# Cross-attention over a tuned schedule: normalised rows earlier, output turns in the narrow banks, maximum rows first in the queue

## The chip, the cores and the metric

The kernel runs on one core of a Trainium2 chip. The metric is the device time of one execution in microseconds, and a kernel is told by the median of its runs. One further execution was recorded by the hardware profiler; its rows are what this text reads.

## The reference

Four batches of 512 tokens (256 columns) attend to 1024 context tokens each with 16 heads of 16 columns; behind it stands a second block with its own attention and eight experts. Only the first part is touched by the change:

```python
xn = (x - mean(x)) / sqrt(var(x) + 1e-5)          # x: 4 x 512 x 256
query, key_, value = heads(xn @ w_q.T), heads(ctx @ w_k.T), heads(ctx @ w_v.T)
query, key_ = rope(query), rope(key_)
scores = einsum('bhqd,bhkd->bhqk', query, key_) / sqrt(16)
attn = softmax(where(mask == 0, -10000, scores))
x = x + merge(einsum('bhqk,bhkd->bhqd', attn, value)) @ w_o.T
```

The second block takes this x, runs layernorm, a small attention, a router and the two best of eight experts, and adds its result.

## The kernel before

**Tiling.** A head's scores are made key by query, so that the weighted sum over the keys is a matmul. The softmax needs a maximum for each query before that, so the scores are made twice: once query by key, only to take the maximum (`max`), and once key by query with the negative maximum as two more rows of the query operand (`score`). Four heads of one batch are a quad, so there are 16 quads (`QUADS`), four to a batch. A quad has 8 groups, one for each 128 keys: 128 groups in all, g0 to g127. Batch b is being attended to in groups 32b to 32b+31.

**One group on each engine.** TensorE makes four scores (L940), the weighted sums of the group before (L955) and two maxima of the next quad (L902, two matmuls each). ScalarE takes the exponential of each score (L608). VectorE reduces each maximum out of PSUM (L748). After the last maximum of a quad VectorE makes the negative maxima and splits them in two pieces (`nm`: L752, L756, L758), TensorE turns them (`mxt`, L907), ScalarE copies them to `mxp`, and SyncE sends them into the query operand (`load_max_rows`, L379). The first score of the quad waits for that transfer. `mxt` of quad q stands 3 groups ahead of the quad's first score.

**Jobs between the groups.** `timed` gives the other work a time in groups and is sorted; each group's jobs stand behind its scores. For the next batch t = b+1 these are `xn` (VectorE normalises the rows, four TENSOR_SCALARs at L700), `xT` (TensorE turns them at L889, ScalarE makes the high piece, VectorE the low one at L726), `q`, `v`, and for batch b+2 `c` and `k`, and `rope`, which GpSimd works through in about eight instructions (L448 to L462). For the batch at hand there are `out` (a quad's sums are turned, L912, and VectorE divides them, L767 and L769), `oT` and `oP` (projection, added to x by VectorE). Every engine runs its own share of this one order, strictly in order, and waits on semaphores.

**Banks.** `narrow` is a ring of three PSUM banks that `in_ring` jobs take in turn: scores, q, k, v, mxt. `wide` is two double banks for all else, maxima among it. A matmul waits until its bank's user before was emptied: by ScalarE for a score, by VectorE for a maximum.

**SyncE's queue** is written by hand and waits in order. For batch b of the loop: the context, maximum rows of quad 4b+1, keys of unit 2t and the stores of `rope`, maximum rows of 4b+2, queries of 2t and more context, queries and keys of unit 2t+1, maximum rows of 4b+3, stores of `rope` for batch t+1 part 0, maximum rows of 4b+4, stores of part 1. A unit is the stacked operand of two quads.

Of the kernel before, what the change touches and what calls it, by code (L numbers as in the profile page):

```python
# [11 lines left out]
ALU = mybir.AluOpType  # L12
# [32 lines left out]
def attention_order():  # L45


    def maxes(quad):
        return [("max", quad, hp, qt, kh) for hp in range(2) for qt in range(QT) for kh in range(2)] + [("nm", quad), ("mxt", quad)]

    before = [("rate", 0), ("xn", 0), ("w", "q"), ("c", 0, 1), ("w", "k"), ("mask", 0), ("xT", 0), ("k", 0, 1, 0), ("k", 0, 1, 1), ("rope", 0, 1), ("c", 0, 0),
              ("q", 0, 0), ("q", 0, 1), ("rope", 0, 2), ("k", 0, 0, 0), ("k", 0, 0, 1), ("rope", 0, 0), ("w", "v"), ("w", "o")]
    before += [("v", 0, g, n) for g in range(2) for n in range(2)]
    before += [("rate", 1), ("c", 1, 0), ("k", 1, 0, 0), ("k", 1, 0, 1), ("rope", 1, 0), ("c", 1, 1)] + maxes(0)
    before += [*maxes(1)[:2], ("k", 1, 1, 0), *maxes(1)[2:AHEAD], ("k", 1, 1, 1), ("rope", 1, 1)]

    timed = []
    for b in range(B):
        g, t = 32 * b, b + 1
        if t < B:  # L60
            timed += [(g, ("xn", t)), (g + 0.5, ("xT", t))]
            timed += [(g + x, ("q", t, n // 2, n % 2)) for n, x in enumerate((3, 4, 6, 7))] + [(g + 7.5, ("rope", t, 2))]
            timed += [(g + 13.2 + n, ("v", t, n // 4, n // 2 % 2, n % 2)) for n in range(8)]
        if t + 1 < B:
            timed += [(g + 16.5, ("c", t + 1, 0)), (g + 20.5, ("c", t + 1, 1))]
            timed += [(g + 21.2 + n, ("k", t + 1, n // 4, n // 2 % 2, n % 2)) for n in range(8)] + [(g + 24.5, ("rope", t + 1, 0)), (g + 28.5, ("rope", t + 1, 1))]
        if b > 0:
            timed += [(g + 2.2, ("oT", b - 1))] + [(g + x, ("oP", b - 1, n // 2, n % 2)) for n, x in enumerate((8, 10, 11, 12))]
    for quad in range(QUADS - 1):
        timed.append((8 * quad + 9.1, ("out", quad)))  # L70
    timed += [(GROUPS - 12.8, ("oT0", B - 1)), (GROUPS - 9.5, ("oP0", B - 1))]
    for quad in range(1, QUADS):
        first, last = max(8 * (quad - 1) - LEAD, 0), 8 * quad - LEAD
        todo = maxes(quad)[AHEAD if quad == 1 else 0:]
        timed += [(first + (last - first) * n / (len(todo) - 2), j) for n, j in enumerate(todo[:-2])] + [(last - 0.01, todo[-2]), (last + 0.1, todo[-1])]
    timed.sort(key=lambda x: x[0])
    late = 1 + max(int(t) for t, j in timed if j[0] in ("max", "nm", "mxt"))

    def steps_of(g):

        here = [j for t, j in timed if int(t) == g]
        tops, rest = [[j for j in here if (j[0] == "max") == is_max] for is_max in (True, False)]
        if g >= late:
            return [("job", ("pair", g)), ("score", 4 * g + 2), ("score", 4 * g + 3), ("weigh", g - 1)] + [("job", j) for j in rest]
        steps = [("score", 4 * g)] + [("job", j) for j in tops[:1]] + [("score", 4 * g + 1)] + [("weigh", g - 1)] * (g > 0)
        steps += [("score", 4 * g + 2)] + [("job", j) for j in tops[1:2]] + [("score", 4 * g + 3)]
        return steps + [("job", j) for j in tops[2:] + rest]

    steps = [steps_of(g) for g in range(GROUPS)]
    after = [("moments", 0), ("warm", GROUPS), ("out", QUADS - 1), ("warm", GROUPS + 1), ("oT1", B - 1), ("warm", GROUPS + 2), ("oP1", B - 1, 0), ("tile0", 0), ("oP1", B - 1, 1), ("warm", GROUPS + 3)]  # L90
    after += [("root0", 0), ("again0", 0), ("root0", 1), ("rates0", 0)]
    order = before + [j for now in steps for what, j in now if what == "job"] + after
    index = {j: n for n, j in enumerate(order)}
    assert len(index) == len(order)
    for b in range(1, B):
        assert index[("xT", b - 1)] < index[("xn", b)] and index[final(order, "q", b - 1)] < index[("xT", b)]
        assert all(index[final(order, "v", b - 1, g)] < index[("c", b, g)] for g in range(2))
        assert b < 2 or index[final(order, "oP", b - 2)] < index.get(("oT", b - 1), index.get(("oT0", b - 1)))
    return order, index, before, steps, after
# [7 lines left out]
def cross_attention(nc, ctx, io, xt, wide, narrow, values, ident, mv1, rates, split_dram, list_dram):  # L107
# [71 lines left out]
    def turned_by_dve(j):  # L179
        return ("rope", j[1], 2 if j[0] == "q" else j[2]) in BY_DVE  # L180
# [24 lines left out]
    pe_no, act_no, dve_no, pool_no = counted(on_pe), counted(on_act), counted(on_dve), counted(on_pool)  # L205

    def in_ring(j):
        return j[0] in ("q", "k", "v", "mxt", "score")

    ring = [j for j in before if in_ring(j)]  # L210
    for now in group_steps:
# [17 lines left out]
    def by_act(j):  # L229
        return act_done, act_no[j]  # L230

    def by_dve(j):
        return dve_done, dve_no[j]
# [17 lines left out]
    def columns(h):  # L251

        return slice(D * h[0], D * h[0] + D) if h else slice(0, 512)
# [7 lines left out]
    def emptied(j):  # L261

        if j[0] == "score":
            return exp_done, j[1] + 1
        if j[0] == "pair":
            return exp_done, 4 * j[1] + 2
        return by_act(j) if in_ring(j) and not (j[0] in ("q", "k") and turned_by_dve(j)) else by_dve(j)

    def slot_emptied(j):

# [37 lines left out]
    def _(sp):  # L308
# [105 lines left out]
        for b in range(B):  # L414
# [11 lines left out]
                load_queries(2 * t)  # L426
            if t + 1 < B:
                load_context(t + 1, 1)
            if t < B:
                load_queries(2 * t + 1)  # L430
                load_keys(2 * t + 1)
            load_max_rows(4 * b + 3)
            if t + 1 < B:
                store_turned(t + 1, 0)
            if t < B:
                load_max_rows(4 * b + 4)
            if t + 1 < B:
                store_turned(t + 1, 1)

    def turn(engine, step, settle, b, part):  # L440
# [208 lines left out]
    def _(dve):  # L649
# [32 lines left out]
        for j in order:  # L682
# [76 lines left out]
            elif kind == "out":  # L759
# [3 lines left out]
                    dve.wait_ge(*by_pe(("oT", b - 1)))  # L763
                if j[1] > 0:
                    dve.wait_ge(*by_dve(("out", j[1] - 1)))
                o = slot[:, 0, :].rearrange("p (q h e) -> p q h e", q=QT, e=32)
                step(nc.vector.reciprocal(rec[:, :].rearrange("p (q h e) -> p q h e", q=QT, e=1), o[:, :, :, DK:DK + 1]))  # L767
                settle()
                last = nc.vector.tensor_tensor(attn[:, :, first:first + 64].rearrange("p q (h d) -> p q h d", d=DK), o[:, :, :, 0:DK],  # L769
# [2 lines left out]
            elif kind == "oP":  # L772
                b, n, i = j[1:]
                xb = xt[:, QT * b + 2 * n + i, :]
                last = nc.vector.tensor_tensor(xb, slot[:, 0, columns((i,))], xb, ALU.add)
            elif kind == "oP1":
                b, n = j[1:]
                xb = xt[:, QT * b + 2 * n:QT * b + 2 * n + 2, :]
# [30 lines left out]
    def _(pe):  # L809
# [31 lines left out]
        def project(j):  # L841
# [12 lines left out]
                return last  # L854
            b, n, i = j[1:]
            t = 2 * n + i
            return product(slot[:, 0, columns((i,))], transposed("oT", slice(P * t, P * t + P)), weight("o"))

        def part(slot, k, t, a, c):

# [9 lines left out]
        def job(j):  # L870
# [37 lines left out]
                                               mh[j[1] % 2][:, qt, :, :, :].rearrange("p i l h -> p (i l h)").bitcast(F32), ident[:, :])  # L908
            elif kind == "out":
                pe.wait_ge(outT_set, j[1] + 1)  # L910
                for qt in range(QT):
                    last = nc.tensor.transpose(slot[:, 0, P * qt:P * qt + P], outT[:, P * qt:P * qt + P], ident[:, :])  # L912
            elif kind in ("oP0", "oP1"):
                k, of = int(kind[2]), ("oT" + kind[2], j[1])
                pe.wait_ge(*by_act(of))
# [998 lines left out]
```

## Time and profile before

| | us |
|---|---|
| median of 3 runs | 824.01 |
| lowest and highest | 822.96, 824.92 |
| the profiled execution | 820.34 |
| its span, first to last instruction | 818.5 |
| TensorE busy in the span | 702.6 |
| VectorE / ScalarE / GpSimd busy | 572.7 / 490.5 / 356.1 |

The first block fills the time from 0 to about 540 us, and its groups run from 92 us on. A row of the timeline gives start, duration, engine, line and operation, output<-inputs with shapes, and in brackets how long the engine had been idle and who released it. "x4" marks a merged run of four instructions, whose duration is that of the whole run.

### The profile page before, as it was taken

What the parts mean: (1) busy time and instruction counts of PE and PEld (TensorE: products, weight loads), DVE (VectorE), ACT (ScalarE), POOL (GpSimd) and SP (SyncE); (2) the same over time, 40 slices, a digit from 0 to 9 for tenths busy, and PEclk for the clock granted to TensorE, in tenths of its full rate; (3) what the DMA queues carried; (4) which work ended last, traced back from release to release, by engine and by line L of the source; (5) the groups of instructions that cost most, each with busy time, mean ns of one, the idle gap of its engine ahead of it and who ended that gap; (6) DMA issues with size and microseconds to landing.
All of it is one profiled execution on the core that took longest, in us unless ns stands there. A gap on an engine that the chain in (4) does not pass through costs nothing. (4 is left out here: it accounts for less than half of the span.)

```text
span 818.5 us, 13501 instructions
## 1 busy us (share of the span) xinstructions
PE 702.6 (86%) x4402; PEld 427.2 (52%) x4402; DVE 572.7 (70%) x930; ACT 490.5 (60%) x968; POOL 356.1 (44%) x262
## 2 busy tenths in 40 slices
PE   3246599989699999699999999988978879999996
PEld 2142333434244444244433343366667779899986
DVE  5949778768777778787788877247997515555553
ACT  2010277767476777476877767856755127766773
POOL 4964515118504129325559880000025722544434
PEclk9675699999899999899999999999999789999999
DMA  9576257764656764214958770029925645623221
GB/s 261 188 229 167 87 164 234 210 206 130 189 172 235 184 205 148 78 69 151 283 204 277 271 261 38 1 89 339 357 48 131 263 107 136 118 33 42 33 33 20
DMA packets 59719, 130.73 MB, mean 160 GB/s; under 512 B 8868, under 2 KB 26308, under 8 KB 58196
## 3 DMA queue, kind: packets, MB, share of 16 engines
q1 hardware_dynamic: 33364, 72.86, 27.9%
q0 software_dynamic: 16848, 35.95, 17.2%
q10 hardware_dynamic: 9440, 21.06, 8.6%
q8 instruction: 38, 0.62, 0.3%
q14 instruction: 29, 0.24, 0.1%
HBM read 80.80 MB, written 69.39 MB: 184 GB/s over the span
## 5 line engine op out<-in xcount | busy, mean ns | idle before, releaser
L748 DVE TENSOR_REDUCE mx<-wide 128x2 f32<-128x1024 f32 x256 | 308.2, 1223 | 86.2 <-PE wide L902 85.4
L608 ACT ACTIVATE probs<-narrow 128x512 f32<-128x512 f32 x492 | 267.6, 599 | 90.3 <-PE narrow L940 87.8
L940 PE MATMUL narrow<-qst,kst 51*128 51x512 f32 x492 | 188.0, 451 | 8.0 <-DMA qst<-mxp 6.2
L902 PE MATMUL wide<-kst,qst 49*128 49x512 f32 x512 | 174.7, 479 | 18.9 <-DMA kst<-k_pieces 9.6
L940 PEld LDWEIGHTS narrow<-qst,kst 51*128 51x128 f32 x492 | 79.6, 187 | 139.5 <-ACT probs L608 66.5
L955 PE MATMUL values<-probs,vaug 128*17 128x512 f32 x1024 | 137.6, 610 | 1.4 <-ACT probs L608 0.8
L1705 POOL DMA_INDIRECT out<-res,token x39 | 60.9, 1561 | 94.4 <-DMA out<-res,token 62.0
L902 PEld LDWEIGHTS wide<-kst,qst 49*128 49x128 f32 x512 | 71.0, 195 | 38.6 <-DVE mx L748 26.0
L453 POOL TENSOR_TENSOR turn_b<-turn_a,tab 128x1024 f32<-128x1024 f32 x10 | 24.1, 2408 | 77.9 <-ACT turn_a L602 77.4
L1237 POOL DMA_DIRECT2D out<-xt x4 | 5.5, 1378 | 114.8 <-DVE xt L1432 114.8
L1730 ACT ACTIVATE h_hi<-narrow 128x512 fp32r<-128x512 f32 x39 | 23.3, 599 | 42.0 <-PE narrow L1810 40.9
L1756 DVE TENSOR_TENSOR h_lo<-narrow,h_hi 128x512 fp32r<-128x512 f32 x39 | 27.0, 692 | 23.2 <-ACT h_hi L1730 23.2
L955 PEld LDWEIGHTS values<-probs,vaug 128*17 128x17 f32 x1024 | 17.1, 95 | 46.8 <-issue 26.2
L1244 POOL DMA_INDIRECT list_rows<-lists,rows_to x32 | 32.3, 1009 | 17.2 <-issue 8.5
L448 POOL TENSOR_SCALAR keep<-keep 128x512 f32<-128x512 int32 x7 | 14.5, 2076 | 55.2 <-ACT turn_a L602 44.4
L1752 DVE TENSOR_TENSOR y_lo<-y_full,y_hi 128x256 fp32r<-128x256 f32 x39 | 16.6, 426 | 31.2 <-ACT y_hi L1717 31.2
L1716 ACT ACTIVATE y_full<-wide,lncol 128x128 f32<-128x128 f32 x78 | 35.8, 459 | 2.2 <-PE wide L1787 2.2
L889 PE MATMUL wide<-ident,xn 128*128 128x128 f32 x32 | 7.8, 424 | 34.2 <-DVE xn L700 20.6
L1717 ACT ACTIVATE y_hi<-wide,lncol 128x128 fp32r<-128x128 f32 x78 | 36.3, 466 | 0.0
L496 POOL CAST c_hi<-craw 128x1024 fp32r<-128x1024 f32 x6 | 6.5, 1079 | 63.6 <-PE narrow L816 59.4
L816 PE MATMUL narrow<-wv_hi,c_hi 128*128 128x256 f32 x64 | 16.0, 332 | 15.5 <-POOL wv_lo L465 15.5
L1801 PE MATMUL wide<-w_hi,y_hi 128*128 x78 | 28.5, 446 | 0.0
(283 smaller groups left out, 1363.9 us busy)
## 6 DMA issues: line engine op xcount, KB each, us to landing
list_rows<-in_w ACTq DMA_DIRECT2D x56, 342.0 KB, 4.8
kst<-k_pieces SPq DMA_DIRECT2D x14, 784.0 KB
k_pieces<-turn_a SPq DMA_DIRECT2D x16, 512.0 KB, 4.6
w_hi<-w_hi SPq DMA_DIRECT2D x16, 512.0 KB, 10.8
w_lo<-w_lo SPq DMA_DIRECT2D x16, 512.0 KB, 11.7
turn_a<-in_w POOLq DMA_DIRECT2D x11, 512.0 KB, 5.6
w_hi<-turn_b POOLq DMA_DIRECT2D x11, 512.0 KB, 3.0
w_lo<-turn_a POOLq DMA_DIRECT2D x11, 512.0 KB, 4.7
```

Of the source, the lines that this page charges most:

```text
L453: step(engine.tensor_tensor(z[:, :, :], a[:, :, :], cos, ALU.mult))
L608: nc.scalar.activation(probs[:, n % NP, :], score_bank(n), ACT.Exp, scale=DK ** -0.5).then_inc(exp_done, 1)
L748: last = nc.vector.tensor_reduce(mx[quad % 2][:, qt, :, hp, kh], slot[:, :, :], axis=AX.X, op=ALU.max)
L902: last = nc.tensor.matmul(slot[:, i, :], qst[u % 3][r:r + R_MAX, h, P * qt:P * qt + P], kst[u % 3][r:r + R_MAX, h, 512 * kh:512 * kh + 512 ...
L940: nc.tensor.matmul(score_bank(n), kst[u % 3][r:r + R_ALL, h, P * kt:P * kt + P], qst[u % 3][r:r + R_ALL, h, :], start=True, stop=True).the ...
L955: last = nc.tensor.matmul(values[32 * hq:32 * hq + DK + 1, :], vaug[b % 2][:, kt, h, :], probs[:, (4 * g + hq) % NP, :], start=kt == 0, st ...
L1244: pool.indirect_dma_start(list_dram, bass.IndirectOffsetOnAxis(rows_to[:, j, i, s:s + 1], 0), lists[j][:, i, s, :].bitcast(U32), None).the ...
L1705: pool.indirect_dma_start(out, bass.IndirectOffsetOnAxis(token[:, n:n + 1], 0), res[n % PIECES][:, :], None, bounds_check=TOKENS - 1, oob_ ...
L1716: nc.scalar.activation(yT[n % 2][:, k, :], y_banks[n % 2][:, k, :], ACT.Identity, **affine)
L1717: last = nc.scalar.activation(yT_hi[n % 2][:, k, :], y_banks[n % 2][:, k, :], ACT.Identity, **affine)
L1756: nc.vector.tensor_tensor(hT_lo[n % 2][:, :, :], h_banks[n % 2], hT_hi[n % 2][:, :, :].bitcast(F32), ALU.subtract).then_inc(h_lo_set, 1)
L1801: last = nc.tensor.matmul(up_banks[n % 2], a[n % 2][:, k, :], w[:, bass.ds(e, 1), k, :].rearrange("p e n -> p (e n)"), start=(i, k) == (0, ...
```

## The change

Five edits. (1) `xn` of batch t moves from group 32b to 32b-3.5, so for batches 2 and 3 it stands in g28 and g60, ahead of `nm`; for batch 1 it stays in g0, since there is nothing before. (2) For batch 1 alone `xT` moves from g0 to g2, and the first two `q` from g3 and g4 to g4 and g5. (3) `out` of all quads but the last and every `oP` take a bank of the narrow ring instead of a wide one. (4) SyncE sends the maximum rows of quad 4b+3 ahead of the queries and keys of unit 2t+1. (5) It sends those of quad 4b+4 ahead of the stores of part 0.

```diff
-            timed += [(g, ("xn", t)), (g + 0.5, ("xT", t))]
-            timed += [(g + x, ("q", t, n // 2, n % 2)) for n, x in enumerate((3, 4, 6, 7))] + [(g + 7.5, ("rope", t, 2))]
+            timed += [(max(g - 3.5, 0), ("xn", t)), (g + (0.5 if b else 2.5), ("xT", t))]
+            timed += [(g + x, ("q", t, n // 2, n % 2)) for n, x in enumerate((3, 4, 6, 7) if b else (4, 5, 6, 7))] + [(g + 7.5, ("rope", t, 2))]
...
-        return j[0] in ("q", "k", "v", "mxt", "score")
+        return j[0] in ("q", "k", "v", "mxt", "score", "oP") or j[0] == "out" and j[1] < QUADS - 1
+
+    def emptied_by_act(j):
+        return j[0] in ("v", "mxt") or j[0] in ("q", "k") and not turned_by_dve(j)
...
+            load_max_rows(4 * b + 3)
             if t < B:
                 load_queries(2 * t + 1)
                 load_keys(2 * t + 1)
-            load_max_rows(4 * b + 3)
+                load_max_rows(4 * b + 4)
             if t + 1 < B:
                 store_turned(t + 1, 0)
-            if t < B:
-                load_max_rows(4 * b + 4)
-            if t + 1 < B:
                 store_turned(t + 1, 1)
...
-                last = nc.vector.tensor_tensor(xb, slot[:, 0, columns((i,))], xb, ALU.add)
+                last = nc.vector.tensor_tensor(xb, slot[:, columns((i,))], xb, ALU.add)
```

VectorE around g28 to g33 before: `nm` of quad 4, eight maxima, then the four `xn` of batch 2 and the low piece of `xT`, the turn of quad 3's output behind it.

```order
L748 TENSOR_REDUCE mx<-wide 128x2 x6
L752 TENSOR_REDUCE nm<-mx 128x16
L756 CAST mh<-nm 128x8x2
L758 TENSOR_TENSOR mh<-nm,mh 128x8x2
L748 TENSOR_REDUCE mx<-wide 128x2 x8
L700 TENSOR_SCALAR xn<-xt,mv,rstd 128x256 x4
L726 TENSOR_TENSOR xT_lo<-wide,xT_hi 128x1024
L748 TENSOR_REDUCE mx<-wide 128x2 x2
L767 RECIPROCAL rec<-wide 128x16
```

The same place in the changed kernel, whose lines are numbered one or two higher.

```order
L749 TENSOR_REDUCE mx<-wide 128x2 x6
L701 TENSOR_SCALAR xn<-xt,mv,rstd 128x256 x4
L753 TENSOR_REDUCE nm<-mx 128x16
L757 CAST mh<-nm 128x8x2
L759 TENSOR_TENSOR mh<-nm,mh 128x8x2
L749 TENSOR_REDUCE mx<-wide 128x2 x8
L727 TENSOR_TENSOR xT_lo<-wide,xT_hi 128x1024
L749 TENSOR_REDUCE mx<-wide 128x2 x2
L768 RECIPROCAL rec<-narrow 128x16
```

The four `xn` moved from behind the eight maxima to ahead of `nm`, and the output's division now reads a narrow bank.

SyncE's queue in the first turn of its loop (b = 0) before, from the queries of unit 2 to the stores of batch 2's keys: L355 and L368 load queries and keys, L379 the maximum rows, L336 stores.

```order
L355 DMA qst<-q_pieces 48x2048 x2
L318 DMA craw<-in_ctxT 128x2x512
L355 DMA qst<-q_pieces 48x2048 x2
L368 DMA kst<-k_pieces 49x4096 x2
L379 DMA qst<-mxp 2x2x512 x2
L336 DMA k_pieces<-turn_a 128x2x512
L336 DMA k_pieces<-turn_b 128x2x512
L336 DMA k_pieces<-turn_a 128x2x512
L379 DMA qst<-mxp 2x2x512 x2
```

And in the changed kernel.

```order
L358 DMA qst<-q_pieces 48x2048 x2
L321 DMA craw<-in_ctxT 128x2x512
L382 DMA qst<-mxp 2x2x512 x2
L358 DMA qst<-q_pieces 48x2048 x2
L371 DMA kst<-k_pieces 49x4096 x2
L382 DMA qst<-mxp 2x2x512 x2
L339 DMA k_pieces<-turn_a 128x2x512
L339 DMA k_pieces<-turn_b 128x2x512
```

The maximum rows of quad 3 moved ahead of unit 3's queries and keys, those of quad 4 ahead of the stores.

## Rows read from the trace of the kernel before

**Rows 1.** Who waited for whom, TensorE, whole span: total us, times, longest.
```profile
PE wide L889 <- DVE xn L700: 20.6, 3, 8.2
PE narrow L940 <- DMA qst<-mxp: 6.2, 4, 2.5
```

**Rows 2.** Timeline of TensorE: start, us, row, [idle before <-releaser]; every gap used below.
```profile
101.30 1.94 PE L889 MATMUL wide<-ident,xn 128*128 128x128 f32 x8 [8.16 <-DVE xn L700]
...
132.93 0.50 PE L902 MATMUL wide<-kst,qst 49*128 49x512 f32 x2 [0.30 <-DVE mx L748]
...
180.50 0.72 PE L940 MATMUL narrow<-qst,kst 51*128 51x512 f32 x1 [2.51 <-DMA qst<-mxp]
...
202.10 0.60 PE L907 MATMUL narrow<-ident,mh 128*8 128x128 f32 x4 [1.17 <-DVE mh L758]
...
209.06 0.50 PE L940 MATMUL narrow<-qst,kst 51*128 51x512 f32 x1 [0.86 <-DMA qst<-mxp]
...
217.37 1.94 PE L889 MATMUL wide<-ident,xn 128*128 128x128 f32 x8 [5.92 <-DVE xn L700]
...
222.88 0.66 PE L912 MATMUL wide<-ident,outT 128*128 128x128 f32 x4 [0.22 <-DVE mx L748]
...
336.18 1.94 PE L889 MATMUL wide<-ident,xn 128*128 128x128 f32 x8 [6.53 <-DVE xn L700]
...
498.54 0.51 PE L902 MATMUL wide<-kst,qst 49*128 49x512 f32 x2 [0.31 <-DVE mx L748]
```

**Rows 3.** Stretches: span, busy PE, PEld, DVE, ACT, POOL, granted clock, DMA share, GB/s.
```profile
180.60:184.00 3.40, 3.40 (x14) 0.99 (x16) 1.23 (x1) 1.52 (x3) 0.00 (x0) 0.50 0.25 93
184.00:187.40 3.40, 3.40 (x26) 1.50 (x22) 2.45 (x2) 2.72 (x6) 1.57 (x1) 1.00 0.17 26
217.40:221.60 4.20, 4.20 (x20) 2.16 (x20) 1.13 (x1) 2.00 (x3) 0.00 (x0) 0.50 0.96 346
```

**Rows 4.** Timeline of VectorE: the normalising, the last maxima of g28, and `nm`.
```profile
94.32 6.83 DVE L700 TENSOR_SCALAR xn<-xt,mv,rstd 128x256 f32<-128x256 f32 x4
...
168.46 0.57 DVE L756 CAST mh<-nm 128x16 fp32r<-128x16 f32 x1
...
197.77 1.23 DVE L748 TENSOR_REDUCE mx<-wide 128x2 f32<-128x1024 f32 x1 [0.41 <-PE wide L902]
199.03 0.19 DVE L752 TENSOR_REDUCE nm<-mx 128x16 f32<-128x32 f32 x1
199.25 2.13 DVE L756 CAST mh<-nm 128x16 fp32r<-128x16 f32 x1
201.42 0.54 DVE L758 TENSOR_TENSOR mh<-nm,mh 128x16 fp32r<-128x16 f32 x1
```

**Rows 5.** Timeline of GpSimd at the same times.
```profile
167.97 1.04 POOL L496 CAST c_hi<-craw 128x1024 fp32r<-128x1024 f32 x1 [9.63 <-PE narrow L816]
...
198.97 2.38 POOL L462 TENSOR_TENSOR turn_b<-turn_b,turn_a 128x1024 fp32r<-128x1024 f32 x1
201.32 1.94 POOL L448 TENSOR_SCALAR keep<-keep 128x512 f32<-128x512 int32 x1
203.34 2.38 POOL L450 TENSOR_TENSOR turn_a<-turn_a,keep 128x1024 f32<-128x1024 f32 x1
```

**Rows 6.** Timeline of SyncE's queue: when transfers are issued.
```profile
160.47 0.76 SPq L368 DMA_DIRECT2D kst<-k_pieces  x2
171.51 1.38 SPq L379 DMA_DIRECT2D qst<-mxp  x2
```

**Rows 7.** Timeline in g32: ScalarE's and VectorE's pieces of `xT`.
```profile
219.34 1.02 ACT L602 ACTIVATE xT_hi<-wide 128x1024 fp32r<-128x1024 f32 x1 [6.92 <-PE wide L889]
...
220.47 1.23 DVE L726 TENSOR_TENSOR xT_lo<-wide,xT_hi 128x1024 fp32r<-128x1024 f32 x1 [3.25 <-PE wide L902]
```

**Rows 8.** Timeline of VectorE and TensorE behind quad 1's output turn.
```profile
158.28 0.42 DVE L769 TENSOR_TENSOR attn<-wide,rec 128x256 f32<-128x256 f32 x1
...
158.48 0.40 PE L940 MATMUL narrow<-qst,kst 51*128 51x512 f32 x1
```

More of the change, by code:

```diff
@@ L266, in emptied @@
             return exp_done, 4 * j[1] + 2
-        return by_act(j) if in_ring(j) and not (j[0] in ("q", "k") and turned_by_dve(j)) else by_dve(j)
+        return by_act(j) if emptied_by_act(j) else by_dve(j)
     def slot_emptied(j):
@@ L765, in _ @@
                     dve.wait_ge(*by_dve(("out", j[1] - 1)))
-                o = slot[:, 0, :].rearrange("p (q h e) -> p q h e", q=QT, e=32)
+                o = (slot if in_ring(j) else slot[:, 0, :]).rearrange("p (q h e) -> p q h e", q=QT, e=32)
                 step(nc.vector.reciprocal(rec[:, :].rearrange("p (q h e) -> p q h e", q=QT, e=1), o[:, :, :, DK:DK + 1]))
@@ L856, in project @@
             t = 2 * n + i
-            return product(slot[:, 0, columns((i,))], transposed("oT", slice(P * t, P * t + P)), weight("o"))
+            return product(slot[:, columns((i,))], transposed("oT", slice(P * t, P * t + P)), weight("o"))
         def part(slot, k, t, a, c):
@@ L910, in job @@
                 pe.wait_ge(outT_set, j[1] + 1)
+                bank = slot if in_ring(j) else slot[:, 0, :]
                 for qt in range(QT):
-                    last = nc.tensor.transpose(slot[:, 0, P * qt:P * qt + P], outT[:, P * qt:P * qt + P], ident[:, :])
+                    last = nc.tensor.transpose(bank[:, P * qt:P * qt + P], outT[:, P * qt:P * qt + P], ident[:, :])
             elif kind in ("oP0", "oP1"):
```

## The prediction

> **What bounds the kernel now.** I read the busy times first (the table above): TensorE is busy 702.6 of 818.5 us, so the time is TensorE's work plus its gaps. The list of who waited for whom [rows 1] names the gaps that the change aims at: 20.6 us for the normalised rows in three waits, 6.2 us for maximum rows in four. The timeline of TensorE [rows 2] puts them in their places: 8.16 us in g0, 5.92 us in g32, 6.53 us in g64; 2.51 us ahead of quad 3's first score and 0.86 us ahead of quad 4's; about 0.3 us behind output turns. Outside these a group takes about 2.65 us of unbroken matmuls, while its two maxima cost VectorE twice 1.23 us [rows 4], less a small overlap. So TensorE bounds the groups and VectorE has only about 0.3 us spare in each: whatever it does besides maxima is soon TensorE's wait.
>
> A long gap costs twice. In 180.6 to 184.0, which begins with the end of the 2.51 us gap, the granted clock is 0.50, that is 1.2 instead of 2.4 GHz, and 14 matmuls run where the next 3.4 us hold 26 [rows 3]. That is some 1.6 us lost. Behind the 5.92 us gap the clock is 0.50 for 4.2 us [rows 3], half of which, 2.1 us, is lost. The 1.17 and 0.86 us gaps are followed by rows at the usual 0.50 us for a score, so they cost only themselves.
>
> **Where the new place of xn is expensive.** Four normalising instructions took 6.83 us in g0 [rows 4], and TensorE waited for four more through 5.92 us in g32. Why so long? Look at `nm` in g28: a CAST of 16 elements took 2.13 us, from 199.25 to 201.38, and GpSimd's L462 ran from 198.97 to 201.35 [rows 4, 5]. In 168.46 the same CAST took 0.57 us and ended at 169.03, GpSimd's L496 at 169.01. So these VectorE instructions stand still until GpSimd's instruction under way has ended. With 6.83 us for four `xn`, each of them paid one GpSimd instruction of `rope`.
>
> In g32 `xn` met only the tail of `rope`. In g28 it meets its middle: L462 from 198.97, L448 from 201.32, L450 from 203.34 and further ones of 2.4 us [rows 5]. The last maximum of g28 ends at 199.00. Now `xn` x4, `nm`, CAST and TENSOR_TENSOR follow. If each waits one GpSimd instruction out: xn ends at 201.5, 203.5, 206.0, 208.5, the CAST at 211.0, `mh` complete at 211.2 instead of 201.96, a delay of 9.2 us. If the first `xn` starts just ahead of L462 (the two are 0.03 us apart), the chain is one instruction shorter: 6.7 us. If the last TENSOR_TENSOR also loses its race, up to 10.5. I take 8.0, between the first two.
>
> `mxt` waits for `mh`, and behind `mxt` in TensorE's order stand all scores. So TensorE's gap in g29 grows from 1.17 to about 9.2 us, and as after the other long gaps 2.1 us go to the clock. Cost: 8.0 + 2.1 = 10.1 us, twice (g29 and g61): **+20.2**.
>
> **What goes in g32 and g64.** TensorE had reached `xT` at 211.45 and ended quad 3's turn at 223.54 [rows 2], 12.1 us. With `xn` ready, the same work takes 0.97 us for `xT` (half of the 1.94 at the low clock), 3.1 us for a group and the turn, and a new wait: the bank of `xT` is free only after ScalarE's copy of 1.02 us, queued behind exponentials, and VectorE's low piece of 1.23 us [rows 7], some 1.1 us more than the work between covers. With 0.6 us for the bank waits that follow because VectorE is behind, that makes 5.8. I take off 12.1 - 5.8 = 6.3 in g32 and, with its longer gap, 6.9 in g64: **-13.2**. Net for the two sites: +7.0, with ends +4.4 and +12.0 for delays of 6.7 and 10.5.
>
> **Batch 1.** `xn` stays in g0 and blocks VectorE until 101.15 as before, but TensorE now does g1 in the meantime, 2.6 us of work, and then waits for a wide bank: VectorE is still in `xn`, and must empty one maximum after it. It stands from about 95.9 to 102.4. The turn in g2 then costs its wait of about a microsecond and the clock stays low as before. **-1.0**, between 0 and -2.6.
>
> **Maximum rows.** Quad 3's rows were issued at 171.51, and the score that needs them began at 180.50 [rows 2, 6]. Ahead of them in the queue were the queries and keys of unit 3, the keys issued from 160.47 on [rows 6]. With these behind, the 2.51 us go, and the 1.6 us of low clock with them. The waits of 6.2 us in all leave 2.8 for quads 7 and 11, where the same order stood: -2.8. Quad 4's 0.86 us goes too, its rows being sent ahead of the stores and TensorE being slower just then. Sum **-7.8**. The other bound is 0: something else in the queue, such as the context, could hold the rows as long. Against it speaks that the 8 KB of rows took 9 us for no other visible reason. Who waits for the transfers moved behind? The keys of unit 3 are first needed for quad 6's maxima, g37, 16 groups or 42 us after `mxt` of quad 3, and they took at most 20 us, from 160.47 to the end of the wait behind them: hidden. Quad 12's rows are now behind unit 7's keys and have 8 groups, 21 us; there it may be short by up to 2 us. I take 0. The stores of part 0 come some 15 us later and are read a batch later.
>
> **Narrow banks.** Eight waits of about 0.30 us stood behind turns without a `v` or `k` job (the first at 132.93, the last at 498.54) [rows 2]. They go: -2.4. But where a `v` or `k` follows the turn (five turns), the second score behind it needs the bank that VectorE empties at 158.70, and it began at 158.48 [rows 8]: about 0.3 us each, +1.5. The divisions and adds themselves are the same instructions. **-0.9**, between -3 and +3.
>
> **Sum.** 20.2 - 13.2 - 1.0 - 7.8 - 0.9 = -2.7. The second block starts when the first ends, and its loads are issued then, so it is passed on whole. Against the profiled execution, 820.34, that is 817.6; the median of the runs shown is 824.01, 0.45% higher, so I forecast **821.3**.
>
> **A rule against the trace.** `mh`'s TENSOR_TENSOR at 201.42 began 0.1 us after GpSimd's L448, which ran until 203.26, yet took 0.54 us and not 1.9 [rows 4, 5]. That is against a wait until the end, for this one instruction of GpSimd. The Trainium skill (SBUF — State Buffer, Who interferes with whom) says that VectorE and GpSimd share one port pair, an exclusive lock held for the whole instruction, which copies, casts and tensor_scalar take, and two SBUF inputs its read side. By that rule `xn` waits L448 out and the sum is the -2.7 above; by the row it is the next rival's -18.6. The trace agrees with the rule for every other pair and not for this one.
>
> **Rivals.**
> *L448 lets VectorE through.* If it holds nothing back beyond 201.96, the first `xn` ends at 201.5, the second at 202.0, the last at 202.65, and `nm` is through at 203.3, just before L450 starts at 203.34 [rows 5]: a delay of 1.35 us. Then the gaps in g29 and g61 are 2.5 us, with up to 1.6 us of clock: the sites give 2 x 1.35 + 2 x 0.8 - 13.2 = -8.9 instead of +7.0, the sum is -18.6: **805.4**. Should only the CAST miss that moment, it waits for L450: delay 4, sum -10.7, **813.3**. For it speaks the 0.54 us row, against it that all other pairs waited to the end.
> *Slower: GpSimd wins every race.* The place is `nm` in g28 and g60. If each of the six VectorE instructions waits one out, the delay is 10.5 at both sites and the sum +2.3; with quad 12's rows 1 us late, +3.3: **827.3**. From a delay of about 10.2 us on the change loses more than 0.2%. For it: the first `xn` is due at 199.00, when L462 has begun.
> *The gains stay out.* The rows of quads 3, 7 and 11 still come late behind other transfers, and half of the 7.8 is lost: -2.7 + 3.9 = +1.2, **825.2**. Against it speaks the same as above.
> *The move doesn't do what it says*: `xn` must be in front of `nm`, which the order of the instructions shows, so I give this no share.
>
> **How the numbers follow.** Forecast (a delay of 6.7 to 9.3 us, sum -5.3 to -0.1): 0.42. L448 lets VectorE through: 0.28, half of it at each end. Slower: 0.16. Gains stay out: 0.14. A measurement of this kernel tells about 0.2%, 1.65 us, from no change. Faster by more: 0.28 plus 0.33 of the forecast's: 0.61. Within: 0.09 and 0.13: 0.22. Slower: 0.16 and 0.01: 0.17. The range leaves out the top of the slower case and the bottom of the rival: 806 to 827.
>
> **What would show it.** TensorE's wait for `mh` (L907 before) in g29 and g61 at 8 to 11 us, and none for `xn` there: the delay is right. 2 to 3 us: L448 lets go. The CAST of `nm` and each `xn` ending with a GpSimd instruction: the mechanism. No wait of the first score for `mxp` in quads 3, 7 and 11, and a clock of 1.00 there: the queue. Waits of scores for VectorE's division, 0.3 us: the banks. A wait for `mxp` at quad 12, or any long wait for the keys at g37, would make the prediction wrong from another side.

## The result, and the profile after

| | before | changed |
|---|---|---|
| median of 10 runs each | 823.74 | 796.78 |
| lowest and highest | 818.60, 828.45 | 792.87, 800.69 |
| ratio of the medians, 95% interval | | 0.9672 [0.9641, 0.9703] |
| the profiled execution, its span | 820.34, 818.5 | 798.63, 796.8 |

The changed kernel is 27 us faster. I had forecast 2.7 us, and 18.6 for the rival in that direction; the range ended at 806. Direction right, size wrong, and range too narrow.

The two traces differ by 21.7 us and the medians by 27, because the profiled execution of before lies low among its runs and that of the changed kernel high among its own. The granted clock goes with that: over the whole execution it was 0.934 in the profiled run of before and 0.927 in that of the changed kernel, whose fastest run (792.87 us) had 0.941 and whose slowest (800.69) 0.925. The stretches of low clock between g0 and the end of attention add up to 44.4 us after and 27.2 us before. These are the three of the changed kernel (columns as in [rows 3]):

```profile
93.20:113.70 20.50, 14.35 (x58) 5.98 (x50) 15.75 (x13) 6.90 (x13) 11.38 (x7) 0.50 0.36 115
199.00:209.20 10.20, 9.77 (x40) 4.09 (x40) 6.55 (x8) 4.75 (x9) 9.81 (x7) 0.50 0.69 222
311.70:325.40 13.70, 13.70 (x55) 5.36 (x54) 8.30 (x8) 7.58 (x14) 12.43 (x7) 0.50 0.32 117
```

The stretch of 2.51 us of waiting and low clock at quad 3 [rows 3] is gone; those at g29 and g61 are longer than the ones in g32 and g64 were.

The page of the changed kernel:

```profile
span 796.8 us, 13501 instructions
...
PE 700.7 (88%) x4402; PEld 427.1 (54%) x4402; DVE 564.6 (71%) x930; ACT 489.0 (61%) x968; POOL 355.3 (45%) x262
```

TensorE's busy time fell by 1.9 us only; the rest are gaps. Its waits, where 20.6 us for `xn` and 6.2 us for `mxp` stood [rows 1] (total us, times, longest):

```profile
PE wide L903 <- DVE mx L749: 11.3, 17, 5.3
...
PE narrow L908 <- DVE mh L759: 7.1, 4, 2.3
```

No wait for `xn` or `mxp` is left. And TensorE's timeline at the places of [rows 2]: g0, g2, quad 3's first score, `mh` in g29 and in g61.

```profile
101.50 0.80 PE L903 MATMUL wide<-kst,qst 49*128 49x512 f32 x2 [5.26 <-DVE mx L749]
...
107.02 0.69 PE L890 MATMUL wide<-ident,xn 128*128 128x128 f32 x2 [0.89 <-DVE mx L749]
...
177.82 0.50 PE L942 MATMUL narrow<-qst,kst 51*128 51x512 f32 x1
...
199.43 0.80 PE L908 MATMUL narrow<-ident,mh 128*8 128x128 f32 x3 [2.32 <-DVE mh L759]
...
311.41 0.79 PE L908 MATMUL narrow<-ident,mh 128*8 128x128 f32 x4 [2.33 <-DVE mh L759]
```

The wait for `mh` in g29 is 2.32 us, where 1.17 stood and I had put 9.2. Why so little is in VectorE's timeline (answering to [rows 4]):

```profile
193.95 1.23 DVE L749 TENSOR_REDUCE mx<-wide 128x2 f32<-128x1024 f32 x1 [0.41 <-PE wide L903]
195.09 3.42 DVE L701 TENSOR_SCALAR xn<-xt,mv,rstd 128x256 f32<-128x256 f32 x4
198.43 0.17 DVE L753 TENSOR_REDUCE nm<-mx 128x16 f32<-128x32 f32 x1
198.64 0.44 DVE L757 CAST mh<-nm 128x16 fp32r<-128x16 f32 x1
199.11 0.18 DVE L759 TENSOR_TENSOR mh<-nm,mh 128x16 fp32r<-128x16 f32 x1
```

and GpSimd's (answering to [rows 5]):

```profile
194.72 2.38 POOL L463 TENSOR_TENSOR turn_b<-turn_b,turn_a 128x1024 fp32r<-128x1024 f32 x1
197.07 1.98 POOL L449 TENSOR_SCALAR keep<-keep 128x512 f32<-128x512 int32 x1
199.13 2.37 POOL L451 TENSOR_TENSOR turn_a<-turn_a,keep 128x1024 f32<-128x1024 f32 x1
```

The first `xn` took 2.16 us and ended at 197.25, just behind L463 (197.10). The other three took 0.69, 0.40 and 0.40 us and ended inside L449 (L448 before), which ran from 197.07 to 199.05. The last TENSOR_TENSOR slipped in at 199.11, ahead of L451 at 199.13. So L449 did not hold the three `xn` to its end. It was not wholly out of the way either. The CAST, which takes 0.17 us alone (experiment 8, at 80.02), began 1.57 us into L449, took 0.44 and ended 0.03 us behind it, the same margin as the held CAST of before (201.38 and 201.35). Experiment 5 leaves `xn` in the same place, and in its g28 the CAST came earlier, 1.26 us into L449. VectorE's and GpSimd's timelines of that kernel:

```profile
198.43 0.18 DVE L757 CAST mh<-nm 128x16 fp32r<-128x16 f32 x1
```

```profile
197.17 1.99 POOL L449 TENSOR_SCALAR keep<-keep 128x512 f32<-128x512 int32 x1
```

In that place it ran in 0.18 us. An instruction that came at the start of L449 or L448 ended 0.64 to 0.79 us after that start: the second `xn` (0.69 us long), the TENSOR_TENSOR of before (0.54 us where it takes 0.18 alone). So what came in the middle of this instruction ran freely, what came at its start lost about 0.3 us, and what came at 1.57 us went on to its end.

**Where the time came from**, by the starts of the first exponential of a group, before minus after: 0.9 us at g0, 0.5 at g12, 4.1 at g26, 0.2 at g32, 7.5 at g34, 10.0 at g46, 10.65 at g60, 6.5 at g64, 12.5 at g66, 16.1 at g88, 19.6 at g110, and 20.7 at the end of attention (544.41 and 523.75). So about 4 us are lost ahead of g32 and 4 ahead of g64, g32 and g64 return 7.3 and 6.0, and the rest comes in steps where I had expected next to nothing. Other edits have a part in these figures (quad 4's wait of 0.86 us for `mxp` in before lies ahead of g32). Experiment 3, which differs from the changed kernel in the place of `xn` alone, gives it by itself: 4.7 and 4.6 us lost ahead, 7.9 and 6.4 returned, 5.0 gained in all.

### The profile page after: what moved, and what is told of

It is laid out like the page before. It is cut to its first block and busy times, and to the rows that moved or that the text cites. A ratio compares the mean times of both kernels' runs of the same rounds, so it can differ in the third digit from the quotient of the medians.

```text
span 796.8 us, 13501 instructions
## 1 busy us (share of the span) xinstructions
PE 700.7 (88%) x4402; PEld 427.1 (54%) x4402; DVE 564.6 (71%) x930; ACT 489.0 (61%) x968; POOL 355.3 (45%) x262
## 5 line engine op out<-in xcount | busy, mean ns | idle before, releaser
L903 PE MATMUL wide<-kst,qst 49*128 49x512 f32 x512 | 183.8, 485 | 21.2 <-DVE mx L749 11.3
L942 PE MATMUL narrow<-qst,kst 51*128 51x512 f32 x492 | 192.0, 466 | 1.8 <-ACT probs L609 1.5
L942 PEld LDWEIGHTS narrow<-qst,kst 51*128 51x128 f32 x492 | 82.3, 193 | 138.3 <-issue 62.4
L957 PE MATMUL values<-probs,vaug 128*17 128x512 f32 x1024 | 141.4, 625 | 1.4 <-ACT probs L609 0.8
L903 PEld LDWEIGHTS wide<-kst,qst 49*128 49x128 f32 x512 | 75.9, 201 | 35.1 <-DVE mx L749 21.2
L449 POOL TENSOR_SCALAR keep<-keep 128x512 f32<-128x512 int32 x7 | 13.8, 1967 | 50.7 <-ACT turn_a L603 50.7
L603 ACT ACTIVATE mxp<-narrow 8x512 f32<-8x512 f32 x16 | 9.2, 576 | 34.0 <-PE narrow L908 34.0
L603 ACT ACTIVATE vaug<-narrow 128x256 f32<-128x256 f32 (+1 forms) x28 | 11.7, 418 | 27.9 <-PE narrow L817 26.8
```

Of the source, the lines that this page charges most:

```text
L903: last = nc.tensor.matmul(slot[:, i, :], qst[u % 3][r:r + R_MAX, h, P * qt:P * qt + P], kst[u % 3][r:r + R_MAX, h, 512 * kh:512 * kh + 512 ...
L942: nc.tensor.matmul(score_bank(n), kst[u % 3][r:r + R_ALL, h, P * kt:P * kt + P], qst[u % 3][r:r + R_ALL, h, :], start=True, stop=True).the ...
L957: last = nc.tensor.matmul(values[32 * hq:32 * hq + DK + 1, :], vaug[b % 2][:, kt, h, :], probs[:, (4 * g + hq) % NP, :], start=kt == 0, st ...
```

## The experiments

Each kernel had six timed runs beside eleven of before; the ratio is to before. "Against the changed kernel" is the difference of the two ratios times 824 us. An interval of a ratio is about 0.3 to 0.4% to each side, so such a difference is known to about 4 us.

**1. The wide banks again** (edit 3 undone).

```diff
-        return j[0] in ("q", "k", "v", "mxt", "score", "oP") or j[0] == "out" and j[1] < QUADS - 1
+        return j[0] in ("q", "k", "v", "mxt", "score")
...
-                last = nc.vector.tensor_tensor(xb, slot[:, columns((i,))], xb, ALU.add)
+                last = nc.vector.tensor_tensor(xb, slot[:, 0, columns((i,))], xb, ALU.add)
...
-            return product(slot[:, columns((i,))], transposed("oT", slice(P * t, P * t + P)), weight("o"))
+            return product(slot[:, 0, columns((i,))], transposed("oT", slice(P * t, P * t + P)), weight("o"))
```

> The changed kernel with edit 3 undone: output turns and projections take wide banks again. Theory A (the banks are the missing gain): the groups with a turn or a projection take about 0.5 us longer each again (3.7 instead of 3.2 us from the maximum of one group to that of the next), 20 such places in all, so about 9 to 10 us come back and the time is near 806. Theory B (the prediction's term of 0.9 us is right and the gain lies in the queue and in xn): within 2 us of the changed kernel's 796.8.

Measured: 809.32 us, 0.9815 [0.9775, 0.9854]; against the changed kernel +11.8. An edit that I had put at -0.9 with a bound of -3 has the largest effect of those that are undone here. The trace of this kernel also waits 0.79 and 0.86 us for `mxp` at quads 12 and 13, which the changed kernel does not, so a part of the 11.8 may be that and not the banks' own.

**2. The old queue** (edits 4 and 5 undone).

```diff
-            load_max_rows(4 * b + 3)
             if t < B:
                 load_queries(2 * t + 1)
                 load_keys(2 * t + 1)
-                load_max_rows(4 * b + 4)
+            load_max_rows(4 * b + 3)
             if t + 1 < B:
                 store_turned(t + 1, 0)
+            if t < B:
+                load_max_rows(4 * b + 4)
+            if t + 1 < B:
                 store_turned(t + 1, 1)
```

> The changed kernel with edits 4 and 5 undone: SyncE's queue in the old order. Theory A: the waits for the maximum rows of quads 3, 7 and 11 come back, 2.5, 1.4 and 1.4 us, with 1.6 us of low clock behind the first, about 7 us in all: near 804. Theory B (the rows would come late or early anyway): no wait of a score for the maximum rows, and no change.

Measured: 800.78 us, 0.9709 [0.9668, 0.9751]; +3.0, and the intervals overlap. I had expected about 7 us. The waits are back but short: 0.82 us at quad 3, 0.97 at quad 7, 0.98 at quad 13. TensorE's timeline of this kernel at quad 3:

```profile
178.06 0.50 PE L944 MATMUL narrow<-qst,kst 51*128 51x512 f32 x1 [0.82 <-DMA qst<-mxp]
```

The rows were issued at 170.77 and used 7.3 us later; in before it was 9.0 us [rows 2, 6].

**3. `xn` back in g32 and g64** (edit 1 undone for batches 2 and 3).

```diff
-            timed += [(max(g - 3.5, 0), ("xn", t)), (g + (0.5 if b else 2.5), ("xT", t))]
+            timed += [(g, ("xn", t)), (g + (0.5 if b else 2.5), ("xT", t))]
```

> The changed kernel with edit 1 undone for batches 2 and 3: xn back in g32 and g64, all else kept. Theory A, from the group starts of the two traces (3.4 and 1.9 us gained between the ends of g28 and g34 and between g60 and g66): 3 to 5 us slower than the changed kernel, near 801, with TensorE waiting 5 to 6 us for xn twice. Theory B (xn's place is the whole of the missing gain): 14 us or more slower.

Measured: 805.20 us, 0.9771 [0.9732, 0.981]; +8.2. The gaps for `xn` are 6.54 and 6.55 us again, the waits for `mh` 0.73 and 0.75. Edit 1 for batches 2 and 3 gains 8.2 us; the prediction had it losing 7.0, and this run's expectation gaining 3 to 5.

**4. The narrow banks alone** in the kernel before (edit 3 and nothing else).

> The kernel before with edit 3 alone. Theory A: 9 to 10 us faster than before, near 814. Theory B (edit 3 is worth 0.9 us, or helps only beside the others): within 2 us of before.

Measured: 811.0 us, 0.9834 [0.9793, 0.9876]; 13.7 us faster than before, more than the 9 to 10 expected. So experiment 1 was no effect of the company that edit 3 keeps.

**5 and 6. Half of edit 3 each**: only the projections narrow, and only the output turns.

```diff
+        return j[0] in ("q", "k", "v", "mxt", "score", "oP")
```

> The changed kernel with only the projections (oP) in the narrow ring, the output turns wide again. Theory A (each of the 12 projections costs about 0.46 us and each of the 8 turns without a v or k job about 0.6 us when it is wide, and no turn costs anything when narrow): 5 to 6 us slower than the changed kernel's 796.8, near 802. Theory B (only the projections matter): 797.

```diff
+        return j[0] in ("q", "k", "v", "mxt", "score") or j[0] == "out" and j[1] < QUADS - 1
```

> The changed kernel with only the output turns in the narrow ring, the projections wide again. Theory A: 5 to 7 us slower than the changed kernel, near 803, with the groups that hold a projection at 3.7 us and those with a turn at 3.1 to 3.2. Theory B (only the turns matter): 797.

Measured: 804.47 us, 0.9744 [0.9714, 0.9774], +5.9 with the turns wide; 803.96 us, 0.9751 [0.9727, 0.9775], +6.5 with the projections wide. The two halves add up to 12.4, and each is about half. Each acts on its own groups: one with a projection, g41, takes 3.24 us in experiment 5 and 3.70 in experiment 6, one with a turn, g42, 3.70 and 2.88. Experiment 6 has something else too: its trace waits 1.58 us for the maximum rows of quad 12, and the clock is low from 426.9 to 433.7 us. That is the wait that I had feared and put at nothing. It isn't in the trace of the changed kernel, and how many of the timed runs of experiment 6 have it is not known.

**7. `xn` in the middle of `rope`** (g25 and g57).

```diff
-            timed += [(max(g - 3.5, 0), ("xn", t)), (g + (0.5 if b else 2.5), ("xT", t))]
+            timed += [(max(g - 6.5, 0), ("xn", t)), (g + (0.5 if b else 2.5), ("xT", t))]
```

> The changed kernel with xn of batches 2 and 3 three groups earlier still, in g25 and g57, where GpSimd is in the two-input part of rope. Theory A (each xn waits one GpSimd instruction out, except that L448, the comparison, lets VectorE through; this alone made g28 cheap): the four xn take 6 to 9 us instead of 3.4, each ending with a GpSimd instruction, TensorE has a gap of 3 to 5 us there and the low clock, and the time is 3 to 8 us above the changed kernel. Theory B (xn is cheap anywhere ahead of its turn): no change.

Measured: 805.32 us, 0.9727 [0.9682, 0.9771]; +4.5, with overlapping intervals and one of its six runs at 795.92, so the total is not clear of zero. The waits are. VectorE's timeline of this kernel, then TensorE's:

```profile
182.67 7.18 DVE L701 TENSOR_SCALAR xn<-xt,mv,rstd 128x256 f32<-128x256 f32 x4
```

```profile
191.04 0.80 PE L903 MATMUL wide<-kst,qst 49*128 49x512 f32 x2 [4.76 <-DVE mx L749]
```

Here no L449 is in reach. The first `xn` (0.94 us) ends with the rest of a GpSimd product, the others (2.55, 2.50 and 1.42 us) with one whole product each, much as in g0 [rows 4].

**8. `xn` where GpSimd rests**: for batch 1 ahead of the loop, behind quad 0's maxima; for batches 2 and 3 in g22 and g54.

```diff
-    before += [("rate", 1), ("c", 1, 0), ("k", 1, 0, 0), ("k", 1, 0, 1), ("rope", 1, 0), ("c", 1, 1)] + maxes(0)
+    before += [("rate", 1), ("c", 1, 0), ("k", 1, 0, 0), ("k", 1, 0, 1), ("rope", 1, 0), ("c", 1, 1)] + maxes(0) + [("xn", 1)]
...
-            timed += [(max(g - 3.5, 0), ("xn", t)), (g + (0.5 if b else 2.5), ("xT", t))]
+            timed += [(g - 9.5, ("xn", t))] * (b > 0) + [(g + (0.5 if b else 2.5), ("xT", t))]
```

> The changed kernel with every xn where GpSimd is idle: batch 1's behind the first quad's maxima, ahead of the groups, batches 2 and 3 at 9.5 groups before their batch (g22, g54). Theory A (GpSimd's instruction is what stretches xn): each four take about 1.4 us, the gap of 5.3 us in g2 and the 2.3 us waits for mh go, with low clock behind them; 8 to 13 us faster than the changed kernel, near 786. Theory B (the four xn cost VectorE the same wherever they are, and g0's gap is its backlog): within 3 us.

Measured: 780.88 us, 0.9473 [0.945, 0.9496]; 16.4 us faster than the changed kernel, more than the 8 to 13 expected, and the lowest of all. VectorE's timeline for batches 1 and 2, then the windows:

```profile
80.32 1.38 DVE L701 TENSOR_SCALAR xn<-xt,mv,rstd 128x256 f32<-128x256 f32 x4
...
167.88 1.37 DVE L701 TENSOR_SCALAR xn<-xt,mv,rstd 128x256 f32<-128x256 f32 x4
```

```profile
92.60:106.20 13.60, 12.71 (x56) 5.73 (x49) 8.23 (x8) 5.99 (x11) 11.11 (x7) 0.50 0.10 34
106.20:480.00 373.80, 367.62 (x2402) 163.02 (x2401) 308.80 (x326) 287.63 (x550) 190.30 (x138) 1.00 0.63 202
```

Four `xn` take 1.38 us instead of 3.4 to 7.2, TensorE's wait for `mh` in g29 and g61 is 0.75 us, and from 106.2 on the granted clock stays at 1.00 to 480.

**9. L449 as a product of two inputs.** The comparison that makes the key mask is replaced by the square of its input, so the mask is left out.

```diff
-            step(engine.tensor_scalar(keep[n % 2][:, :], keep[n % 2][:, :].bitcast(I32), 0.0, 0.0, ALU.is_equal, ALU.is_equal))
+            step(engine.tensor_tensor(keep[n % 2][:, :], keep[n % 2][:, :], keep[n % 2][:, :], ALU.mult))
```

> The changed kernel with GpSimd's comparison L449 (L448 before) replaced by a product of two SBUF inputs of the same size, at the same place in rope; the key mask is left out by this. It tests whether the cheapness of xn in g28 comes from that one instruction. Theory A (a comparison lets VectorE through, a two-input product holds it to its end): the second, third and fourth xn each end with a GpSimd instruction, the four take 8 us or so instead of 3.4, mh is about 7 us later, the gap at mxt in g29 and g61 is about 9 us instead of 2.3, and the time is 14 to 19 us above the changed kernel. That is the case that the prediction took as likeliest. Theory B (the comparison is not what matters, xn slips in between any two instructions there): no change.

Measured: 805.38 us, 0.9775 [0.974, 0.9811]; +8.5. VectorE's, GpSimd's and TensorE's timelines of this kernel around g28:

```profile
191.51 7.13 DVE L701 TENSOR_SCALAR xn<-xt,mv,rstd 128x256 f32<-128x256 f32 x4
...
198.76 2.17 DVE L757 CAST mh<-nm 128x16 fp32r<-128x16 f32 x1
```

```profile
192.56 1.09 POOL L449 TENSOR_TENSOR keep<-keep 128x512 f32<-128x512 f32 x1
193.73 2.34 POOL L451 TENSOR_TENSOR turn_a<-turn_a,keep 128x1024 f32<-128x1024 f32 x1
196.15 2.34 POOL L454 TENSOR_TENSOR turn_b<-turn_a,tab 128x1024 f32<-128x1024 f32 x1
198.57 2.34 POOL L456 TENSOR_TENSOR turn_a<-turn_a,tab 128x1024 f32<-128x1024 f32 x1
```

```profile
201.29 1.01 PE L908 MATMUL narrow<-ident,mh 128*8 128x128 f32 x4 [7.76 <-DVE mh L759]
```

GpSimd's instruction became shorter, 1.09 instead of 1.98 us, and VectorE's four became longer: 1.24, 1.12, 2.50 and 2.50 us, each ending with one of GpSimd's, and the CAST with L456. TensorE waits 7.76 us for `mh`. That is the picture that I had predicted, brought about by taking away the one instruction that lets VectorE through. The time is not: I had expected +14 to 19. By the group starts of the two traces about 4 us are lost at each site ahead of g32 and g64, less than the 5.4 us by which each wait grew. One reason may be the clock: at g29 it is low for 10.2 us as in the changed kernel, but 5 of them lie within the wait.

**10. Batch 1's `xT` and `q` back in g0 and g3** (edit 2 undone).

```diff
-            timed += [(max(g - 3.5, 0), ("xn", t)), (g + (0.5 if b else 2.5), ("xT", t))]
-            timed += [(g + x, ("q", t, n // 2, n % 2)) for n, x in enumerate((3, 4, 6, 7) if b else (4, 5, 6, 7))] + [(g + 7.5, ("rope", t, 2))]
+            timed += [(max(g - 3.5, 0), ("xn", t)), (g + 0.5, ("xT", t))]
+            timed += [(g + x, ("q", t, n // 2, n % 2)) for n, x in enumerate((3, 4, 6, 7))] + [(g + 7.5, ("rope", t, 2))]
```

> The changed kernel with edit 2 undone: xT of batch 1 in g0 and its first two q in g3 and g4. From the group starts the two kernels stand level at g12 (0.5 us apart): 0 to 1.5 us slower, with a gap of 8 us for xn in g0 in place of 5.3 and 0.9 us. A rival by which the turn in g2 is worth more than a group: 3 us or more.

Measured: 796.55 us, 0.9656 [0.9624, 0.9688]; -1.3, nothing that can be told from zero. TensorE again stands 8.15 us in g0 for `xn`, and the clock is low there for 10.3 us, from 91.9 to 102.2, instead of 20.5.

**11. Experiment 8 with `xT` of batch 1 in g0** and its `q` from g3 on.

> The faster version (every xn where GpSimd is idle, e8) with xT of batch 1 back in g0, since its rows are ready by then. Theory: TensorE needs no longer wait for xn in g0, and a turn there differs from one in g2 only by the bank waits: within 1.5 us of e8's 780.9. Rival: g0 starts while VectorE is still behind with the four maxima of quad 1, and the turn waits there: 2 us slower.

Measured: 781.35 us, 0.9475 [0.9436, 0.9514]; as experiment 8. No effect of the place of `xT` is to be seen, neither with `xn` late nor with `xn` early.

**12. The new queue alone** in the kernel before (edits 4 and 5 and nothing else).

> The kernel before with edits 4 and 5 alone, SyncE's queue. Theory A (the prediction's term of 7.8 us holds for the kernel before): the waits of 2.5, 0.9, 1.4 and 1.4 us for maximum rows and the low clock behind the first go: near 816. Theory B (what e2 showed for the changed kernel, 2 to 4 us, is the edit's worth in both): near 820.

Measured: 816.96 us, 0.9901 [0.987, 0.9932]; 8.2 us faster than before, with a trace 6.2 us shorter in span. No wait for `mxp` at quads 3, 4 and 7 is left, and one of 0.31 us at quad 12. By the starts of groups 4.2 us are gained at quad 3, against the 2.51 + 1.6 = 4.1 that I had predicted.

## Why the prediction was wrong, and where it was right

**The new place of `xn`: predicted +20.2, wrong.** The step that failed is "If each waits one GpSimd instruction out", taken for L448 too: "I take 8.0, between the first two." The delay of `mh` was 1.15 us at both sites (2.32 and 2.33 against 1.17 and 1.19). Of the four, one waited L463 out and three ended inside L449. The rival that I gave 0.28 had the mechanism, and nearly the size, 1.35 us. The evidence was one row, the 0.54 us of `mh`'s TENSOR_TENSOR [rows 4, 5], and I weighed it as an exception against the many other pairs. But the question at g28 was not how most of GpSimd's instructions behave, it was how L448 does, and that row bore on it. The trace had a second one like it: 0.54 us at 320.24, in g60. Experiment 9 shows it directly: another kind of instruction at the same place, and a wait of 7.8 us appears. Experiments 7 and 8 are the two ends: 7.2 us for four `xn` where no L449 is near, 1.4 us where GpSimd rests.

The Trainium skill (SBUF — State Buffer, Who interferes with whom) says that the pair of ports is an exclusive lock for the whole instruction. Experiment 9 agrees for two-input products (1.24, 1.12, 2.50, 2.50 and 2.17 us, each to the end of GpSimd's), and the timeline after does not for the integer comparison of 1.98 us, during which three of VectorE's instructions ran in 0.40 to 0.69 us.

The clock was part of that step: 2.1 us a site. The stretches behind the 2.3 us waits are 10.2 and 13.7 us long at 0.50, longer than the 4.2 us that I took my price from. Against experiment 3 the changed kernel loses 4.7 and 4.6 us ahead of g32 and of g64, of which 1.6 are the longer wait (2.3 against 0.7). What is left, about 3 us, is more than the 2.1. So this price was too small in this trace; the delay was too large by more.

**g32 and g64: predicted -13.2, right in size.** The traces get back 7.3 and 6.0 us there, and 7.9 and 6.4 against experiment 3. With what is lost in front, edit 1 gives 5.0 us by that pair of traces, and 8.2 by the medians of experiment 3, which are known to about 4 us.

**Narrow banks: predicted -0.9 with a bound of -3, wrong**, and by experiments 1 and 4 worth 11.8 to 13.7 us. The step that failed is "Eight waits of about 0.30 us stood behind turns ... They go: -2.4", with the projections at nothing, since no wait was listed behind them. The list misled me. This is a projection and, behind it, a turn, on TensorE in the kernel before:

```profile
245.80 0.72 PE L902 MATMUL wide<-kst,qst 49*128 49x512 f32 x2
...
247.36 0.50 PE L940 MATMUL narrow<-qst,kst 51*128 51x512 f32 x1
247.84 0.50 PE L902 MATMUL wide<-kst,qst 49*128 49x512 f32 x2
...
249.49 0.49 PE L902 MATMUL wide<-kst,qst 49*128 49x512 f32 x1
...
250.74 0.50 PE L940 MATMUL narrow<-qst,kst 51*128 51x512 f32 x1
251.54 0.50 PE L902 MATMUL wide<-kst,qst 49*128 49x512 f32 x2 [0.30 <-DVE mx L748]
...
253.18 0.50 PE L902 MATMUL wide<-kst,qst 49*128 49x512 f32 x1
```

And in the changed kernel, the same two groups:

```profile
238.21 0.73 PE L903 MATMUL wide<-kst,qst 49*128 49x512 f32 x2
...
239.78 0.50 PE L942 MATMUL narrow<-qst,kst 51*128 51x512 f32 x1
239.78 0.73 PE L903 MATMUL wide<-kst,qst 49*128 49x512 f32 x2
...
241.43 0.73 PE L903 MATMUL wide<-kst,qst 49*128 49x512 f32 x2
...
242.69 0.50 PE L942 MATMUL narrow<-qst,kst 51*128 51x512 f32 x1
242.69 0.73 PE L903 MATMUL wide<-kst,qst 49*128 49x512 f32 x2
...
244.51 0.50 PE L903 MATMUL wide<-kst,qst 49*128 49x512 f32 x1
```

After a score the maximum's matmul can start at once: both are at 239.78, and both at 242.69. In before it came 0.48 us behind the score after the projection, with no wait in brackets, and 0.80 us behind it after the turn, with 0.30 in brackets. What it waited for is in VectorE's timeline of before:

```profile
246.56 1.23 DVE L748 TENSOR_REDUCE mx<-wide 128x2 f32<-128x1024 f32 x1 [0.41 <-PE wide L902]
...
250.26 1.23 DVE L748 TENSOR_REDUCE mx<-wide 128x2 f32<-128x1024 f32 x1 [0.65 <-PE wide L902]
```

These reductions end at 247.79 and 251.49, and the matmuls start 0.05 us behind each, at 247.84 and 251.54. There are two wide banks. The projection or the turn took one, so the next maximum needed the one that VectorE was still reading the last maximum from. The score's row has a length of 0.50 us, and a wait that lies beneath that length is not listed: 0.80 - 0.50 = 0.30. From start to start the group with the projection fell from 249.49 - 245.80 = 3.69 to 241.43 - 238.21 = 3.22 us, the one with the turn from 253.18 - 249.49 = 3.69 to 244.51 - 241.43 = 3.08. The Trainium skill (Perfetto Trace Analysis, Tensor Engine Instruction) says that TensorE's profile "estimates the end time", which fits these rows: starts can be compared, ends and the idle times made from them less well.

Such steps stand in both pairs of kernels that differ in edit 3 alone, before and experiment 4, and experiment 1 and the changed kernel, at the same groups and within 0.1 us: twelve groups with a projection, 5.6 us in all; ten with a turn without a `v` or `k` job behind it, 0.47 to 0.88 us each, 6.0 in all; and five turns with one behind, each 0.25 to 0.30 us slower, 1.4. That is 10.2 us of the 11.8. The waits for `mxp` in experiment 1 (0.79 and 0.86 us) could be the rest. By these numbers experiment 5, with the turns wide, should lose 4.6 and experiment 6, with the projections wide, 5.6; they lost 5.9 and 6.5, within what such differences can tell. The 0.3 us for the five turns was the one part of the term that was right, in sign and size.

**The queue: predicted -7.8, right for the kernel that I read it from.** Alone it gave 8.2 us. Inside the changed kernel it is worth 3.0, since with the old order the stalls there are only 0.8 to 1.0 us: the rows take 7.3 instead of 9.0 us from issue to use, and TensorE arrives at another time. Why they are quicker there was not tried. The transfers moved behind were hidden, as said: no wait for the keys at g37. Quad 12's rows, which I feared up to 2 us late, cost nothing in the changed kernel. SyncE's queue there (answering to [rows 6]):

```profile
171.41 1.27 SPq L382 DMA_DIRECT2D qst<-mxp  x2
172.79 1.06 SPq L358 DMA_DIRECT2D qst<-q_pieces  x2
173.99 0.69 SPq L371 DMA_DIRECT2D kst<-k_pieces  x2
```

**Batch 1: predicted -1.0 within 0 to -2.6.** The gap of 8.16 us became 5.26 and 0.89 as described, but g4 starts 0.58 us earlier than before and g0 already 0.92, so nothing was gained between them, and experiment 10 shows no gain either. The gap was cut, and the low clock took back what it gave: it lasts 20.5 us there, in which TensorE is busy for 14.35, while in before it lasts 10.2, of which TensorE is busy for 4.2. Half of the difference in busy time is about 5 us, by my estimate. Why the low stretch is longer was not tried apart; in the other kernels with edit 2 and `xn` in g0 it lasts 10 to 20.5 us, in the four without edit 2 (before and experiments 4, 10 and 12) always 10.2 or 10.3.

**The sum.** With the terms at their measured values: edit 1 for batches 2 and 3 -8.2, narrow banks -11.8, queue -3.0, batch 1 about 0, together -23 of the 27 us; the remaining 4 are within the errors of three differences, and are open. The forecast failed on two independent terms, both toward the faster side, and the range did not take the second in: its bound was worked out from the listed waits, so it shared their fault. None of the slower cases came about: GpSimd won one race, not six, and no wait for `mxp` is left in the changed kernel.

## What to carry to other kernels

A wait that is not listed behind a matmul may still be there: compare starts and the length of a whole repeated stretch between two places of the same work, with and without the suspected job, before putting a bank conflict at nothing. In before, a plain group of 2.65 us stood beside groups of 3.69 us for work that needs 3.1 to 3.2, and 22 groups of that kind were worth as much as the two gaps of 6 us that drew the eye. And of work on VectorE that contends with GpSimd, ask first for a time when GpSimd rests (four instructions in 1.4 us, here worth 16 us beyond the change), and look up the rows on the very instruction that it will meet.

## What the runs showed of the hardware that I had not expected

- An integer comparison on GpSimd (TENSOR_SCALAR, int32 to f32, 128x512, 1.98 us) let VectorE's TENSOR_SCALARs (0.69, 0.40, 0.40 us), in experiment 5 its CAST (0.18 us) and in before its TENSOR_TENSOR (0.54 us) run, while GpSimd's two-input products held them to their own end. It did so in its middle only: what came at its start ended 0.64 to 0.79 us after that start, and a CAST that came 1.57 us into it ended with it. Whether it is the type, the single input or the operation that makes the difference, the runs do not tell: experiment 9 changed all three.
- Beside two-input products the two engines took strict turns: four short VectorE instructions cost the rest of the product under way and three whole ones (6.83 us in g0, 7.18 in experiment 7, 7.13 in experiment 9), not one.
- A stretch at the low clock at a gap of 2.3 us lasted 10.2 and 13.7 us in the changed kernel, 6.9 and 3.4 in experiment 10 with nearly the same gaps, at one of 7.76 us (experiment 9) 10.2, and behind 2.51 us in before 3.4. The length of a gap did not tell how long the clock stays at the lower of its two levels, and that makes the price of a gap uncertain by several microseconds. With no gap over 1.2 us (experiment 8) no low stretch appeared between 106.2 and 480.
